# Gated-slot attention between two feed-forward blocks: the diagonal of the level outputs summed on VectorE, the level matmuls cut to column groups, all engines reordered

## The edit

Three parts. (1) The four `a2d` matmuls of a turn go; the diagonal is summed on VectorE by four multiply-and-accumulate instructions of 128 x 128 on SBUF (`diagonal_outputs`), and `A2` starts as identity times that sum. Their second operand, a copy of w transposed (`XT0`), gets two buffers. (2) `outputs` of a level runs, for each of its two chunk pairs, 4 matmuls (levels up to 16) of 32 stationary and 32 moving columns, or 2 of 64 and 64 (levels 32 and 64), in place of one of 128 and 128; each writes its own quarter or half of the PSUM partitions. In all 48 matmuls a turn in place of 14. (3) The streams of TensorE, VectorE, ScalarE and GpSimd get a new order, and the PSUM banks a new assignment; the scores of levels 4 and 8 move to the end of the turn before, the residual add to the turn's end. The work on the other tiles is as before.

```diff
+def near_targets(t, l, i, j, parts):
+
+    if l == P // 2:
+        return pat(t, i * (P // 2) + j * P, (1, P // 2))
+    n = P // (2 * parts)
+    return pat(t, i * (P // 2) + j * n, (P, 2), (1, n))
+
+
+def near_odd(t, i, j, parts):
+
+    return pat(t, 1 + i * P + j * (P // parts), (HALF - 1, 2), (2, P // (2 * parts)))
...
+                def diagonal_outputs(done):
+
+                    for c in range(C):
+                        nc.vector.scalar_tensor_tensor(unused[:, c, :], au[:, c, :], 1.0, XT0[u % 2][:, c, :], ALU.mult,
+                                                       ALU.mult, accum_out=dg[:, c:c + 1]).then_inc(done, 1)
...
-                    pe_late_done("a2d")
-                    tt(chunks(A2), chunks(bank["a2d"]), eye).then_inc(dve_late, 1)
-                    merge(1)
...
+                    dve.wait_ge(act_late, after(ACT_LATE, "e3", u))
+                    diagonal_outputs(dve_late)
+                    dve.wait_ge(dve_late, after(DVE_LATE, "dg3", u))
+                    tt(chunks(A2), eye, own_rows(dg)).then_inc(dve_late, 1)
...
-                def outputs(l):
-                    if l > 1:
-                        pool_done(f"y{l}")
-                    for i in range(2):
-                        last = nc.tensor.matmul(pair_columns(bank[f"a2_{l}"], i), ck_(S[l], i),
-                                                odd_targets(aT, i) if l == 1 else pair_columns(Y[l], i),
-                                                start=True, stop=True)
-                    last.then_inc(pe_late, 1)
...
-                    act_done("aT")
-                    for c in range(C):
-                        last = nc.tensor.matmul(ck_(bank["a2d"], c), ck_(w, c), ck_(aT, c), start=True, stop=True)
-                    last.then_inc(pe_late, 1)
-                    outputs(1)
-                    outputs(2)
-                    outputs(4)
...
+                def outputs(l, done):
+                    parts = 4 if l <= 16 else 2
+                    for i in range(2):
+                        for j in range(parts):
+                            held = slice(j * (P // parts), (j + 1) * (P // parts))
+                            into = near_targets(bank[f"a2_{l}"], l, i, j, parts)[held]
+                            last = nc.tensor.matmul(into, ck_(S[l], i)[:, held], near_odd(aT, i, j, parts) if l == 1
+                                                    else near_targets(Y[l], l, i, j, parts), start=True, stop=True)
+                    last.then_inc(done, 1)
...
+                    outputs(1, pe_late)
+                if early:
+                    project("q", 2)
+                if late:
+                    pe.wait_ge(pool_late, after(POOL_LATE, "y2", u))
+                    outputs(2, pe_late)
+                    pe.wait_ge(pool_late, after(POOL_LATE, "y4", u))
+                    outputs(4, pe_late)
+                if early:
+                    project("q", 3)
...
+                    outputs(8, pe_late)
+                if early:
+                    pe.wait_ge(act_early, after(ACT_EARLY, "g", n))
+                    project("v", 0)
+                    pe.wait_ge(act_early, after(ACT_EARLY, "w", n))
+                    transpose("wT", lambda c: ck_(w, c), pe_early)
+                if late:
+                    pe.wait_ge(pool_late, after(POOL_LATE, "y16", u))
+                    pe.wait_ge(dve_late, after(DVE_LATE, "a2_1", u))
+                    outputs(16, pe_late)
```

More of the change, by code:

```diff
@@ L565, in attention_phase @@
         XT = {l: sb(f"XT{l}", [P, 2, P]) for l in LEVELS}
-        XT[0] = sb("XT0", [P, C, P])
+        XT0 = [sb(f"XT0{i}", [P, C, P]) for i in range(2)]
+        dg = sb("dg", [P, C])
+        unused = sb("unused", [P, C, P])
         XTB = sb("XTB", [P, C - 1, P])
@@ L747, in turn @@
                     pool.wait_ge(act_early, after(ACT_EARLY, "s0", u))
[L748 to L752, removed]
+                    pool.wait_ge(dve_early, after(DVE_EARLY, "m2", u))
+                    add_level(2, pool_late)
+                    pool.wait_ge(dve_early, after(DVE_EARLY, "m4", u))
+                    pool.wait_ge(pool_late, after(POOL_LATE, "ad2", u))
+                    add_level(4, pool_late)
+                    pool.wait_ge(dve_late, after(DVE_LATE, "m8", u))
+                    pool.wait_ge(pool_late, after(POOL_LATE, "ad4", u))
+                    add_level(8, pool_late)
+                    pool.wait_ge(dve_late, after(DVE_LATE, "m16", u))
+                    pool.wait_ge(pool_late, after(POOL_LATE, "ad8", u))
+                    add_level(16, pool_late)
+                    pool.wait_ge(dve_late, after(DVE_LATE, "m32", u))
+                    pool.wait_ge(pool_late, after(POOL_LATE, "ad16", u))
+                    add_level(32, pool_late)
                     pool.wait_ge(dve_late, after(DVE_LATE, "mst", u))
@@ L755, in turn @@
                     tt(s[:, P:T], s[:, P:T], tmp[2][:, :], ALU.add).then_inc(pool_late, 1)
-                    add_level(64, "adst")
-                    if stats is not None:
-                        deviation(stats)
-                    pool.wait_ge(act_late, after(ACT_LATE, "aT", u))
[L760 to L763, removed]
+                    pool.wait_ge(dve_late, after(DVE_LATE, "m64", u))
+                    pool.wait_ge(pool_late, after(POOL_LATE, "adst", u))
+                    add_level(64, pool_late)
+                if stats is not None:
+                    deviation(stats)
+                if late:
+                    pool.wait_ge(act_late, after(ACT_LATE, "aT", u))
+                    decay_rows(2, pool_late)
+                    decay_rows(4, pool_late)
+                    decay_rows(8, pool_late)
+                    decay_rows(16, pool_late)
+                    decay_rows(32, pool_late)
                 if early:
                     pool.wait_ge(act_early, after(ACT_EARLY, "w", n))
-                    if late:
-                        pool.wait_ge(pe_late, after(PE_LATE, "a2_1", u))
                     tt(paired(S[1], 1), sources(w, 1), target_ends(g, 1)).then_inc(pool_early, 1)
@@ L775, in turn @@
                 if early:
+                    pool.wait_ge(act_early, after(ACT_EARLY, "c4", n))
+                    pool.wait_ge(dve_early, after(DVE_EARLY, "p4", n))
                     decay_sources(4)
@@ L915, in turn @@
                     silu_folded(w, "w")
+                    act.wait_ge(pe_early, after(PE_EARLY, "q", n))
+                    first_tap("q")
                     silu_folded(X, "w")
-                    if late:
-                        act.wait_ge(pool_late, after(POOL_LATE, "y2", u))
+                    act.wait_ge(act_early, after(ACT_EARLY, "g", n))
                     keep_decays(2)
-                    pe_early_done("wT")
+                    silu_folded(k, "k")
+                    act.wait_ge(pe_early, after(PE_EARLY, "wT", n))
@@ L937, in turn @@
+                    act.wait_ge(dve_early, after(DVE_EARLY, "p16", n))
+                    keep_decays(32)
+                    act.wait_ge(pe_early, after(PE_EARLY, "x4T", n))
+                    pair_rows(4)
+                    act.wait_ge(pe_early, after(PE_EARLY, "x8T", n))
+                    pair_rows(8)
+                    act.wait_ge(act_early, after(ACT_EARLY, "h32", n))
+                    act.wait_ge(dve_early, after(DVE_EARLY, "p32", n))
                     keep_decays(64)
+                    act.wait_ge(pool_early, after(POOL_EARLY, "b16", n))
@@ L1077, in turn @@
-                    level_scores(64)
+                    level_scores(32, dve_late)
                 if early:
-                    if late:
-                        dve.wait_ge(act_late, after(ACT_LATE, "sg", u))
+                    dve.wait_ge(act_late, after(ACT_LATE, "sg", u))
                     nc.vector.tensor_scalar(tap[:, :], per_head[:, n % NH, :], 1.0, None,
                                             ALU.mult).then_inc(dve_early, 1)
+                if stats is not None:
+                    row_stats(stats)
@@ L1087, in turn @@
+                if early and edge is None:
+                    dve.wait_ge(act_early, after(ACT_EARLY, "acc_k", n))
+                    conv("k", 1)
+                if late:
+                    dve.wait_ge(pe_late, after(PE_LATE, "sT", u))
                     nc.vector.tensor_reduce(nmx[:, :], chunks(bank["sT"]), AX.X, ALU.max,
                                             negate=True).then_inc(dve_late, 1)
-                    own_late("mx")
+                    dve.wait_ge(dve_late, after(DVE_LATE, "mx", u))
@@ L1101, in turn @@
+                    conv("w", 1)
+                    dve.wait_ge(dve_early, after(DVE_EARLY, "cw1", n))
+                    conv("w", 2)
+                if late:
+                    dve.wait_ge(pe_late, after(PE_LATE, "a2_1", u))
+                    dve.wait_ge(dve_late, after(DVE_LATE, "a2d", u))
+                    merge(1)
                 if early:
-                    conv("w", 1)
```

(243 more changed lines are left out.)

466 lines of the change are left out of this document (193 added, 273 removed), and 3 rows, old and new, of the table bank.

## The program it belongs to

```python
x = x + 0.5 * ffn(layernorm(x), w1, w2, w3)
# attention on layernorm(x); q, k, v, w: projection, 4-tap causal convolution, silu; w also l2-normalised
g = log_sigmoid(h @ Wf1 @ Wf2); beta = sigmoid(h @ Wb)
for t in range(512):                       # a scan over the rows
    bw = beta[t] * w[t]
    Sk = Sk * exp(g[t])[None, :] + k[t][:, None] * bw[None, :]
    Sv = Sv * exp(g[t])[:, None] + bw[:, None] * v[t][None, :]
    a  = softmax(q[t] @ Sk * SCALE)
    o[t] = a @ Sv
o = o * rsqrt(mean(o * o) + eps) * norm_w * sigmoid(gate)
x = x + o @ Wo
x = x + 0.5 * ffn(layernorm(x), w1, w2, w3)
```

## Where the time went without the edit

| what | value |
| --- | --- |
| time, median of 3 runs | 3064.88 us (3059.52 to 3068.61) |
| profiled execution | 3062.89 us, span 3061.2 us |
| TensorE matmul busy | 2937.7 us, 96% |
| TensorE weight load busy | 2068.1 us, 68% |
| VectorE busy | 2183.8 us, 71% |
| ScalarE busy | 1625.3 us, 53% |
| GpSimd busy | 1349.5 us, 44% |
| chain that ended last | last feed-forward alone: TensorE 8% of the span |

### One profiled run, no edit

One profiled execution on the slowest core, in us unless ns is written; L12 is line 12 of the kernel. 1 busy time (PEld: TensorE's weight loads), 2 busy tenths in 40 slices (PEclk: granted clock), 3 DMA queues, 4 the chain that ended last, 5 costly groups with the idle time before them and its releaser, 6 DMA issues. The chain is left out here.

```text
span 3061.2 us, 44753 instructions
## 1 busy us (share of the span) xinstructions
PE 2937.7 (96%) x14918; PEld 2068.1 (68%) x14918; DVE 2183.8 (71%) x4724; ACT 1625.3 (53%) x3682; POOL 1349.5 (44%) x1999
## 2 busy tenths in 40 slices
PE   5999699999999999999999999999999999996999
PEld 4887466666666666666666666666666666664887
DVE  6553488787785887877868777777678777773553
ACT  3110376666665666666656666666666666660110
POOL 0000465555554555555545555555455555550000
PEclk8999899999999999999999999999999999998999
DMA  6100311111111111111011111110111111105000
GB/s 242 54 14 20 108 37 35 32 47 32 46 32 58 49 56 33 46 32 49 28 62 48 55 32 46 35 45 28 48 49 52 32 49 32 46 27 182 14 14 28
DMA packets 89638, 151.15 MB, mean 49 GB/s; under 512 B 9152, under 2 KB 30784, under 8 KB 89024
## 3 DMA queue, kind: packets, MB, share of 16 engines
q1 hardware_dynamic: 89408, 148.29, 15.1%
HBM read 127.02 MB, written 21.23 MB: 48 GB/s over the span
## 5 line engine op out<-in xcount | busy, mean ns | idle before, releaser
L714 POOL TENSOR_TENSOR Y<-aT,D 128x256 f32<-128x256 f32 x384 | 274.5, 751 | 495.8 <-ACT aT L907 495.8
L714 POOL TENSOR_TENSOR s<-s,tmp 128x256 f32<-128x256 f32 (+1 forms) x448 | 353.8, 790 | 292.2 <-DVE tmp L970 255.0
L714 POOL TENSOR_TENSOR X<-S,D 128x256 f32<-128x256 f32 x384 | 288.5, 751 | 176.8 <-ACT S L867 88.5
L217 ACT ACTIVATE sig<-up_ps 128x512 f32<-128x512 f32 x88 | 52.7, 599 | 473.1 <-PE up_ps L356 473.0
L356 PE MATMUL up_ps<-h_hi,wq 128*128 128x512 f32 x704 | 284.2, 404 | 9.9 <-DVE wq L276 8.6
L356 PE MATMUL up_ps<-h_lo,wq 128*128 128x512 f32 x704 | 280.7, 399 | 0.0
L1276 PE MATMUL ps<-hT,slot_k 128*128 128x512 f32 x512 | 264.0, 602 | 1.3 <-ACT beta L826 1.3
L1276 PE MATMUL ps<-hT,slot_q 128*128 128x512 f32 x512 | 261.8, 593 | 0.0
L1276 PE MATMUL ps<-hT,slot_v 128*128 128x512 f32 x512 | 261.7, 594 | 0.0
L1276 PE MATMUL ps<-hT,slot_w 128*128 128x512 f32 x512 | 260.3, 593 | 0.0
L1297 PEld LDWEIGHTS ps<-AM,XT 128*128 128x128 f32 x1536 | 206.5, 192 | 58.6 <-issue 42.9
(11 more groups left out here) (187 smaller groups left out, 6882.9 us busy)
## 6 DMA issues: line engine op xcount, KB each, us to landing
slot_k<-in_wk_dram SPq DMA_DIRECT2D x64, 256.0 KB, 2.6
slot_w<-in_ww_dram SPq DMA_DIRECT2D x64, 256.0 KB, 2.6
slot_q<-in_wq_dram SPq DMA_DIRECT2D x64, 256.0 KB, 2.6
slot_v<-in_wv_dram SPq DMA_DIRECT2D x64, 256.0 KB, 2.6
wo<-in_wo_dram SPq DMA_DIRECT2D x64, 256.0 KB, 3.8
wq_dram<-wq SPq DMA_DIRECT2D x3, 2816.0 KB, 24.0
wq<-wq_dram SPq DMA_DIRECT2D x9, 768.0 KB, 12.1
raw<-in_w_dram SPq DMA_DIRECT2D x8, 704.0 KB, 10.7
```

Source lines behind the costliest of these rows:

```text
L217: nc.scalar.activation(sig[:, n % 2, :], up_ps[0][pair["tile", b, m]][:, :], ACT.Sigmoid).then_inc(sig_ready, 1)
L714: return nc.gpsimd.tensor_tensor(out, in0, in1, op)
```

## Forecast, written ahead of the run

The prediction took TensorE to bound the attention part, busy 2137 of 2160 us. Its terms: 3065 - 57 (diagonal) - 58 (cut outputs) + 40 (new waits) = 2990 us, 8 times in 10 between 2910 and 3080.

## On the chip

The kernel now needs 2.9% less time.

The changed kernel takes 2976.6 us (median of 4, 2974.2 to 2978.6) against 3064.1 us before: ratio 0.9713, 95% interval 0.9698 to 0.9727, about 88 us less.

The account below looks back on a forecast made before the run.

Parts of the forecast that it names:

- minus 58 us for the cut: Level outputs on TensorE: 96 narrow records at likeliest 2.2 us a turn against 3.1, 0.9 less, 58 us in all.
- plus 40 us for the order: New order of the streams: tighter turns and new TensorE waits take back about 0.6 us a turn, 40 us.
- What leaves TensorE's queue comes off the time: Attention turns: TensorE bounds, so work removed from it shortens the time until another engine's answers come too late.
- The diagonal, 57 us: Diagonal's eight TensorE records go, 0.89 us a turn, 57 us over 64 turns; VectorE pays at most 1.2 us a turn.
- the feared waits: TensorE waiting for merges ahead of level 16 and the transposes, within the 40 us taken back.
- The forecast's way to a slower kernel: Small output matmuls don't overlap: 5.6 us a turn, some 3200 us at worst, 3110 half hidden; slower overall 0.20.

## Review

### Why the prediction came out as it did

The main cause: the new order took away TensorE's waits, and only with them away did the diagonal's matmuls come off the time. The order alone (with its PSUM banks), with the diagonal on TensorE and the outputs whole, took 3036.3 us, 29 us less than before. The diagonal on VectorE on top of it took 2979.9 us, 56 us less. The outputs on column groups brought the kernel to 2976.6 us, 3 us that the intervals don't tell from nothing. In the old order the diagonal on VectorE alone took 3085.8 us, 20 us more than before, and the cut alone 3066.8 us, no change.

- The forecast was 2990 us, in a range of 2910 to 3080, and 2976.6 us were measured. Two of its three terms were off and offset each other in part: minus 58 us for the cut and plus 40 us for the order stand against about minus 3 and minus 29. That the total came within 14 us is in part luck.
- "What leaves TensorE's queue comes off the time": this premise failed for the old order. TensorE's busy share of 99% there was read as a queue without waits, but a turn held 0.55 us of waits, of which 0.10 us shows as idle: the two records of a 512-column matmul are drawn 1.02 us long together and usually start 0.86 us ahead of the next, so a shorter wait is covered. In the stretch from the last projection matmul of w to the matmuls that sum the state, a chain through ScalarE, with steps of GpSimd and VectorE in it, set the length: 18.73 us before and 18.70 us with the cut outputs. In the new order 5.7 us more of TensorE's own work stand in this stretch, so that TensorE sets it: 23.9 us with the diagonal on TensorE and 23.0 us with it on VectorE, outputs whole, and from w's convolution on ScalarE waits 4.1 us for TensorE, where it waited 0.3 us before. What binds there is read from the traces; no run shortened ScalarE's work, but where the diagonal alone moved, one step of VectorE grew by 0.32 us and the stretch by 0.30.
- The diagonal, 57 us: right in size for the new order, 56 us measured. VectorE paid 0.97 us for the four sums, within the 1.2 allowed. In the old order the same step lost, as the saving lay in the stretch that TensorE didn't set, and the turn grew by 0.29 us. There the start value of the mixing matrix, now read from SBUF alone, took 1.00 us beside GpSimd's products in place of 0.68 from PSUM, and 0.69 us in the new order, where it ends before they begin. The sums themselves delayed nothing: the start value begins 4.0 us behind that matmul of w with and without them, and its 0.32 us more reach ScalarE's last decays as 0.3 us. That GpSimd's products are what lengthens it is read from the overlap, and was not isolated.
- The outputs, 0.9 us a turn less: mis-sized, it was 0.06 us. The 96 narrow records were put at 2.2 us and took 1.93, so the overlap was forecast well. What was left out is that each block of them lengthens the matmuls at its two ends, by 1.13 us a turn over six blocks. With only the two adjacent levels 2 and 4 cut, the kernel took 2964.9 us, 12 us less than with all levels cut. The Trainium skill, TensorEngine Tiling (Array Packing), Key Properties, says that a change of the tiling mode drains TensorE; the trace agrees, with about 0.2 us a block.
- The order, 40 us taken back: wrong in sign. It gave 29 us, as its turn has no gap on TensorE, and the feared waits for merges ahead of level 16 and the transposes of w cost nothing that the timeline shows.
- The forecast's way to a slower kernel, 96 loads and matmuls issued one by one at 0.03 us each, 5.6 us a turn, did not happen: a further level of 16 narrow records took 0.13 us, 8 ns a record with its load. The 0.03 us stands in no row, and half of that way's extra time would have given 3136 us, not the 3110 named.

### What to carry to other kernels

Where several engines run in lockstep turns, split the turn at the points where one engine hands over to the next, and ask in each part who sets its length; work taken off an engine in a part that another sets comes back as a wait, as it did here in both places tried. Judge the bound by spacing from start to start against the rule for that shape, not by the busy share. Cut small matmuls into column groups only where several stand back to back, since each block pays at both ends; and where a change has parts, an undone order can hide what the other part is worth.

### What was not expected of the hardware

- A float32 level of 16 records of 32 stationary and 32 moving columns adds 0.13 us behind another such level, 8 ns a record, while records on the full array with 128 columns take 0.11 us each; going in and out costs about 0.1 us each. A lone level of 64-column groups costs 0.38 us and the two ends, against 0.445 us whole, and so loses by that sum.
- The same VectorE product of identity and diagonal, 128 x 512 with both operands in SBUF, took a mean of 0.69 us in the changed kernel and 1.00 us in the old order, where it ran beside GpSimd's products. The Trainium skill, SBUF — State Buffer, SBUF: two separate sides, says that a VectorE operation with two SBUF inputs and a GpSimd operation that reads SBUF hold one port pair by turns; the two means agree with that, and the GpSimd product beside it took 1.19 us where the mean of these products before was 0.75.
